# V transposed ahead of x and of the scores in a fused attention and residual kernel

## The edit

TensorE transposes V (from `kp`) at the head of a step, and each x transpose waits for ScalarE's copy of V out of the same bank. ScalarE copies V ahead of making `hi`. The K projection comes straight behind the scores and waits for the readers of the transposed x. Besides, ScalarE copies the first of y's four banks, which VectorE did, and VectorE fills `kp` ahead of its fourth `first_layer` part rather than behind it.

```diff
@@ tensor, body
-                if nxt:
-                    pe.wait_ge(x_in, 16 * (t + 2))
-                    for i in range(KT):
+                if cur:
+                    pe.wait_ge(dve_kp, t + 1)
+                    for j in range(4):
                         if not later(t) and prev:
-                            pe.wait_ge(act_k, 4 + i + 1)
+                            pe.wait_ge(act_k, 4 + j + 1)
...
+                        for g in range(4 * j, 4 * j + 4):
+                            last = pe.transpose(w_bank(j)[:, (g % 4) * P:(g % 4 + 1) * P],
+                                                kp[:, g, :, :].rearrange("p c e -> p (c e)"), ident[:, :])
+                        last.then_inc(pe_v, 1)
+                if nxt:
+                    pe.wait_ge(x_in, 16 * (t + 2))
+                    for i in range(KT):
+                        pe.wait_ge(act_v, 4 * t + i + 1)
                         for q in range(Q):
                             last = pe.transpose(w_bank(i)[...], xtok_v[...], ident[:, :])
                         last.then_inc(pe_t, 1)
                 if cur:
-                    pe.wait_ge(dve_kp, t + 1)
...  (scores, as before)
-                    for j in range(4):
-                        if nxt:
-                            pe.wait_ge(act_xtb, 4 * (t + 1) + j + 1)
-                            pe.wait_ge(dve_lo, 4 * (t + 1) + j + 1)
-                        for g in range(4 * j, 4 * j + 4):
-                            last = pe.transpose(w_bank(j)[...], kp[:, g, :, :]..., ident[:, :])
-                        last.then_inc(pe_v, 1)
                 def k_projection(*tiles):
                     def bank_free(m):
-                        pe.wait_ge(act_v, 4 * t + m + 1)
+                        pe.wait_ge(act_xtb, 4 * (t + 1) + m + 1)
+                        pe.wait_ge(dve_lo, 4 * (t + 1) + m + 1)
@@ scalar, body: the V copies go from behind x_with_bias(3) to here
+                if cur:
+                    if prev:
+                        act.wait_ge(pe_pv, 4 * t)
...
+                    for j in range(4):
+                        act.wait_ge(pe_v, 4 * t + j + 1)
+                        act.activation(vt[:, 512 * j:512 * (j + 1)], w_bank(j), ACT.Copy).then_inc(act_v, 1)
                 if nxt:
...
@@ scalar, body, at the end of prev
+                    if cur:
+                        act.wait_ge(dve_bp, 2 * (t + 1))
+                    act.wait_ge(pe_y, 4 * (t - 1) + 1)
+                    if later(t):
+                        act.wait_ge(stored[0], 16 * (t - 1))
+                    act.activation(yb_v[:, 0, :], g_bank(0), ACT.Copy).then_inc(act_y, 1)
@@ vector, body
                 if prev:
-                    for m in range(KT):
+                    for m in range(3):
                         first_layer(m)
                 if nxt:
...
                     dve.tensor_copy(kp[...], kq_v).then_inc(dve_kp, 1)
                 if prev:
+                    first_layer(3)
+                if prev:
...
-                    for b in range(Q):
+                    for b in range(1, Q):
...
                         dve.tensor_copy(yb_v[:, b, :], g_bank(b)).then_inc(dve_y, 1)
```

More of the change, by code:

```diff
@@ L208, in cond_resid_kernel @@
         pe_hilo = sem("pe_hilo")
-        act_hi, act_xtb, act_k, act_v, act_exp, act_aq, act_ahi, act_z, act_bp = (
-            sem(n) for n in ("act_hi", "act_xtb", "act_k", "act_v", "act_exp", "act_aq", "act_ahi", "act_z", "act_bp"))
+        act_hi, act_xtb, act_k, act_v, act_exp, act_aq, act_ahi, act_z, act_y, act_bp = (
+            sem(n) for n in ("act_hi", "act_xtb", "act_k", "act_v", "act_exp", "act_aq", "act_ahi", "act_z", "act_y", "act_bp"))
         dve_sub, dve_rsum, dve_inv, dve_prob, dve_turned = (
@@ L241, in chunk_before, with y_there @@
             return max((k for k in range(n) if place(k) == place(n)), default=None)
+        def y_there(eng, t, b):
+            if b == 0:
+                eng.wait_ge(act_y, t + 1)
+            else:
+                eng.wait_ge(dve_y, 3 * t + b)
         def group(a, part, col):
@@ L318, in body @@
                     for b in range(Q):
-                        sp.wait_ge(dve_y, 4 * (t - 1) + b + 1)
+                        y_there(sp, t - 1, b)
                         sp.dma_start(out[Q * (t - 1) + b], yb_v[:, b, :]).then_inc(stored[b], 16)
@@ L520, in body @@
             def body(t, r, nxt, cur, prev):
+                if cur:
+                    pe.wait_ge(dve_kp, t + 1)
+                    for j in range(4):
+                        if not later(t) and prev:
+                            pe.wait_ge(act_k, 4 + j + 1)
+                        elif not prev:
+                            pe.wait_ge(act_u, 2 * CH)
+                            pe.wait_ge(act_ul, 1)
+                        for g in range(4 * j, 4 * j + 4):
+                            last = pe.transpose(w_bank(j)[:, (g % 4) * P:(g % 4 + 1) * P],
+                                                kp[:, g, :, :].rearrange("p c e -> p (c e)"), ident[:, :])
+                        last.then_inc(pe_v, 1)
                 if nxt:
@@ L524, in body @@
                     for i in range(KT):
-                        if not later(t) and prev:
-                            pe.wait_ge(act_k, 4 + i + 1)
-                        elif not prev:
-                            pe.wait_ge(act_u, 2 * CH)
-                            pe.wait_ge(act_ul, 1)
+                        pe.wait_ge(act_v, 4 * t + i + 1)
                         for q in range(Q):
@@ L543, in body @@
                         if later(t):
-                            pe.wait_ge(dve_y, 4 * (t - 2) + j + 1)
+                            y_there(pe, t - 2, j)
                         elif prev:
@@ L554, in body @@
                         last.then_inc(pe_s, 1)
-                    for j in range(4):
-                        if nxt:
-                            pe.wait_ge(act_xtb, 4 * (t + 1) + j + 1)
-                            pe.wait_ge(dve_lo, 4 * (t + 1) + j + 1)
-                        for g in range(4 * j, 4 * j + 4):
-                            last = pe.transpose(w_bank(j)[:, (g % 4) * P:(g % 4 + 1) * P],
-                                                kp[:, g, :, :].rearrange("p c e -> p (c e)"), ident[:, :])
-                        last.then_inc(pe_v, 1)
                 def k_projection(*tiles):
                     def bank_free(m):
-                        pe.wait_ge(act_v, 4 * t + m + 1)
+                        pe.wait_ge(act_xtb, 4 * (t + 1) + m + 1)
+                        pe.wait_ge(dve_lo, 4 * (t + 1) + m + 1)
                     def part_ready(i):
@@ L639, in body @@
                         else:
-                            pe.wait_ge(dve_y, 4 * (t - 2) + b + 1)
+                            y_there(pe, t - 2, b)
                         for i in range(KT):
@@ L753, in x_with_bias @@
                                    bias=bias[:, 1, i:i + 1]).then_inc(act_xtb, 1)
+                if cur:
+                    if prev:
+                        act.wait_ge(pe_pv, 4 * t)
+                    else:
+                        act.wait_ge(st_u[1], 32)
+                    for j in range(4):
+                        act.wait_ge(pe_v, 4 * t + j + 1)
+                        act.activation(vt[:, 512 * j:512 * (j + 1)], w_bank(j), ACT.Copy).then_inc(act_v, 1)
                 if nxt:
@@ L771, in body @@
                     x_with_bias(3)
[L772 to L780, removed]
                 def k_out(m):
```

## The program it belongs to

```python
# layer 0, per sample (modulated_linear: weights scaled by a style, then normalized)
kx = modulated_linear(x, s, k_aff_w, k_aff_b, k_w, k_b).reshape(B, N, 16, 32)
q = k = v = kx
A = softmax(einsum('bnhd,bnjd->bnhj', q, k) / sqrt(32))
out = einsum('bnhj,bnjd->bnhd', A, v).reshape(B, N, F)
x = x + modulated_linear(out, s, o_aff_w, o_aff_b, o_w, o_b)
# layer 1: a low-rank layer (rank 30), its left factor decoded from the condition
U = (s @ W_dec + b_dec).reshape(B, 513, 30)
param = U @ V
x = x + einsum('bsd,bde->bse', x, param[:, :-1]) + param[:, -1][:, None]
```

## Where the time went without the edit

| what | value |
|---|---|
| time, median of 2 runs | 734.92 us (731.7 to 738.15) |
| time of the profiled execution | 730.85 us |
| its span | 729.1 us |
| granted TensorE clock | 0.975 |
| TensorE busy (matmul) | 667.5 us (92%) |
| VectorE busy | 552.7 us (76%) |
| ScalarE busy | 478.8 us (66%) |
| GpSimd busy | 167.9 us (23%) |
| chain that ended last | PE 57%, DVE 18%, DMA 10%, ACT 9% |

### Its profile

The page is one execution under the profiler, slowest core; times in us unless marked ns, Lnnn a source line. Parts: engine busy times, 40 slices in busy tenths (PEclk is TensorE's granted clock), DMA queues, the critical chain, the costliest instruction groups (busy, mean ns, idle before and its releaser), DMA issues.

```text
span 729.1 us, 19050 instructions
## 1 busy us (share of the span) xinstructions
PE 667.5 (92%) x7582; PEld 558.8 (77%) x7582; DVE 552.7 (76%) x1262; ACT 478.8 (66%) x1138; POOL 167.9 (23%) x301
## 2 busy tenths in 40 slices
PE   6998687799999999999999999999999999898766
PEld 6776466688888888888888888878887888787655
DVE  0364384697979797979797979888897979796953
ACT  2673164786959595959595958687776868692640
POOL 5104301222222213040503140312222222222020
PEclk9999978899999999999999999999999999999989
DMA  8978842727181727272726364554536282815141
GB/s 242 360 250 240 259 117 58 188 69 237 54 243 53 203 87 216 73 219 77 219 87 188 117 176 131 150 156 132 174 116 190 68 238 61 244 47 157 46 132 58
DMA packets 73816, 111.77 MB, mean 153 GB/s; under 512 B 14196, under 2 KB 39876, under 8 KB 71808
## 3 DMA queue, kind: packets, MB, share of 16 engines
q1 hardware_dynamic: 64000, 86.02, 38.4%
q0 software_dynamic: 9728, 24.54, 13.2%
HBM read 40.26 MB, written 20.97 MB: 84 GB/s over the span
## 4 chain that ended last, share of the span: by engine, by line
PE 57%; DVE 18%; DMA 10%; ACT 9%; issue 2%; SPq 2%; POOL 0%; DVEq 0%; ACTq 0%; POOLq 0%
PE Wp L600 17%; PE Wp L456 16%; DMA arena<-kp 5%; PE Gp L623 5%; DVE lo L980 4%; PE Gp L551 3%; DVE lo L998 3%; DVE arena L1083 3%; ACT hi L765 3%; DMA u_scratch<-arena 3%; PE Gp L642 3%; PE Wp L419 2%; ACT arena L786 2%; ACT arena L752 2%; PE Wp L561 2%
## 5 line engine op out<-in xcount | busy, mean ns | idle before, releaser
L365 POOL DMA_DIRECT2D arena<-arena x105 | 61.8, 596 | 331.3 <-ACT arena L786 331.1
L600 PE MATMUL Wp<-hi,w_hi 128*128 128x512 f32 x256 | 101.4, 396 | 11.7 <-DVE lo L998 6.4
L765 ACT ACTIVATE hi<-Wp,par 128x128 fp32r<-128x128 f32 x240 | 68.2, 425 | 53.0 <-PE Wp L531 53.0
L600 PE MATMUL Wp<-lo,w_hi 128*128 128x512 f32 x256 | 100.9, 394 | 0.0
L600 PE MATMUL Wp<-hi,w_lo 128*128 128x512 f32 x256 | 100.8, 394 | 0.0
L456 PE MATMUL Wp<-hi,w_hi 128*128 128x512 f32 x240 | 96.0, 400 | 2.7 <-ACT arena L780 2.7
L456 PE MATMUL Wp<-hi,w_lo 128*128 128x512 f32 x240 | 94.5, 394 | 0.0
L456 PE MATMUL Wp<-lo,w_hi 128*128 128x512 f32 x240 | 94.3, 393 | 0.0
L786 ACT ACTIVATE arena<-Wp,bias,par 128x128 f32<-128x128 f32 x240 | 86.6, 459 | 7.9 <-PE Wp L456 7.9
L809 ACT ACTIVATE hi<-arena,par 128x128 fp32r<-128x128 f32 x256 | 81.8, 406 | 7.5 <-DMA arena<-arena 6.1
L850 ACT ACTIVATE arena<-Gp 128x512 f32<-128x512 f32 x64 | 37.9, 598 | 73.0 <-PE Gp L623 66.8
(11 more groups left out here) (106 smaller groups left out, 1150.0 us busy)
## 6 DMA issues: line engine op xcount, KB each, us to landing
arena<-arena SPq DMA_DIRECT2D x263, 64.0 KB, 2.6
arena<-in_x_dram SPq DMA_DIRECT2D x16, 1024.0 KB, 5.8
out_dram<-arena SPq DMA_DIRECT2D x64, 256.0 KB, 3.4
arena<-arena POOLq DMA_DIRECT2D x249, 64.0 KB, 3.3
arena<-in_L_cond_W_dec_dram SPq DMA_DIRECT2D x64, 240.0 KB, 6.5
arena<-kp SPq DMA_DIRECT2D x30, 256.0 KB, 4.8
arena<-kp POOLq DMA_DIRECT2D x30, 256.0 KB, 5.5
u_scratch<-arena SPq DMA_DIRECT2D x4, 1024.0 KB, 8.8
```

Of the source, the lines that this page charges most:

```text
L600: last = pe.matmul(w_bank(m), a[1][:, i, m * P:(m + 1) * P], b[:, i, :], start=(i == 0 and n == 0), stop=(i == KT - 1 and n == 2))
L765: last = act.activation(hi[:, i, q * N:(q + 1) * N], w_bank(i)[:, q * N:(q + 1) * N], ACT.Copy, scale=factor(t + 1, SK, i, q))
```

## Measured

The kernel now needs 5.1% more time.

The changed kernel takes 773.14 us (median of 11 runs, 765.64 to 776.12) against 735.35 us: ratio 1.0514, 95% interval 1.0468 to 1.0561. It is 37.8 us slower, about twice the loss forecast, and above the range. The profiled execution took 773.6 us, its span is 771.8 us and its granted clock 0.944; before it was 0.975. TensorE was busy for 685.9 us (89% of the span), against 667.5 us (92%).

A forecast was written before the change was run, and what follows sets the result against it. The prediction took TensorE as nearly full and a gapless VectorE/ScalarE chain with 0.57 us of slack as deciding the step. A loss of 1.5 us in some 14 steps, 21 us on 734.92, gave 755 us, range 740 to 766.

The forecast's parts named there:

- The direction: Whole kernel: slower by over 2% at chance 0.70, within 2% at 0.21, faster by over 2% at 0.09.
- The main cause: VectorE/ScalarE chain from hi to second attended lo: starts about 2.1 us later against 0.57 us slack, 1.5 us lost a step.
- TensorE's side: Scores to O projection: K projection starts a microsecond earlier, but O's second part waits until about 383.65 instead of 382.14.
- The step that failed: O projection's second part: its later start costs 1.5 us a step, in some 14 steps 21 us.
- The step that was left out: First step: no term of its own; the forecast only had the loss recur in some 14 steps.
- The two side parts: Early kp copy and VectorE's one y copy less: touch only waits that the later scores hide anyway.
- The rival: VectorE chain: idle absorbs the 2.1 us, TensorE keeps 1.1 us in 14 steps, about 720 us; faster by over 2%: 0.09.

## Afterwards

### Why the prediction was right about the chain and wrong about the time

Forecast were 755 us (740 to 766); measured were 773.14 us. The direction and the first cause were right; two further losses were missed. Of the 42.7 us that the traces differ by, 21.5 come from the late start of the chain through hi and lo, 17.6 from steps that ran longer still, nearly all of it at TensorE's lower clock, and 5.0 from step 0.

- **The main cause, as forecast: V ahead of x starts hi late, and the chain behind hi has almost no slack.** The forecast put hi 2.1 us later (its own terms add up to 2.0: ScalarE's y copy starts near 361.2 and takes 0.6, V's copies 2.05, and hi had started at 361.87) and the loss at 1.5 us a step. Measured in the traces: hi starts 1.91 us later after the step's first transpose. The second attended lo (VectorE's part of the attended values, for the second part of the O projection) ends 1.95 us later, where it had 0.57 us to spare. A step at full clock takes 39.60 us instead of 37.95, 1.65 lost; in 13 steps 21.5 us. That this is the 21 us of the forecast has some luck in it: that sum had 14 steps of 1.5 us. The proof is in the row maxima, 2.48 us of VectorE work in that chain: without them a step of the changed kernel fell from 39.60 us at full clock to about 37.22, and its time from 773.1 to 727.7 us, as the lower clock went too, while the kernel before stayed (738.1 us, ratio 1.0023, interval 0.9979 to 1.0068). And the changed kernel with TensorE kept busy in the new waits and with step 0 in the old order, so with the late chain alone, took 754.67 us, 22.2 over the kernel before (13 to 28 by the interval).
- **TensorE's side was right about the K projection and only in part about the wait.** The forecast let the K projection start a microsecond earlier; it started 1.4 us earlier, and this only lengthened the wait ahead of the O projection. The forecast put that wait at the second part of the O projection alone. Measured are 1.84 us ahead of its first matmul, for attended hi, and 0.60 us ahead of the second part, for the second attended lo. The gain meant for TensorE does exist: with the chain shortened by the row maxima the changed order takes about 37.22 us a step, and the old order about 37.95.
- **The step that failed: a wait was priced at its own length.** The sum of the forecast, 14 steps of 1.5 us, took the O projection at the speed it had before. Behind the new waits the granted clock fell in nine of 13 steps: the O projection from its second part on took 9.77, 10.96 and 12.61 us in three successive steps, at a granted clock of 1.00, 0.89 and 0.76, with matmuls 0.427 us apart where the clock was low and 0.227 where not. With that, 13 steps took 17.6 us more than 39.60 each. With nine idle matmuls in the waits, which let nothing start earlier, 16.1 us of this went: nearly all of those steps took 39.60 us, three looked at in stretches at a clock of 1.00. So the slow matmuls came from TensorE standing still and not from the order of the work. The time of that kernel, 765.52 us in 4 runs, shows only 7.6 us of it. The Trainium skill, "TensorE: Matmul & The Clock Gate", Part 1, says that a gate passes half or all of the clock's pulses by how busy the array has lately been. The trace agrees: the O matmuls follow each other at 0.427 or at 0.227 us, and those 0.427 us apart come right behind the waits. Why the other four steps kept the full clock behind waits of the same length stays open.
- **The step that was left out: step 0.** The forecast priced steady steps alone. In step 0 the V copies write a buffer that the setup's last store still reads. Before, only the K projection stood behind that wait; after, x's transposes and the scores do too. The distance from the end of the store to the first z grew from 65.0 to 70.1 us; with step 0 alone in the old order it was 65.2. Over the traces of this case, one of each of eight kernels, it is 62.7 to 65.7 us in the five with step 0 in the old order and 68.3 to 71.4 in the three with the changed one (at 71.4 with idle matmuls in step 1, too), so the loss is there, and its 5 us are good to some 2 or 3. The time of the kernel with step 0 alone in the old order scattered too much (758 to 773 us) to show it.
- **The two side parts cost nothing, as forecast, with V in its old place.** ScalarE's copy of y's first bank and the earlier kp, alone on the kernel before, gave 734.17 us, ratio 0.9995. In the changed order they were not tried alone; the timeline leaves the y copy next to nothing there, as V's copies start 0.75 us behind the first transpose of the step and hi before, with ScalarE idle, started 0.77 us behind it.
- **The rival did not hold.** It said that idle time of VectorE would take up the delay (720 us). VectorE had next to no idle time between lo and the second attended lo (busy 16.08 of the 16.33 us from 365.24 to 381.57 in the kernel before), and nothing took the delay up.

The three losses add up to 44.1 us in the traces, less 1.7 us that the steps before had above 37.95, plus 0.5 us in the last steps: 42.9, where the spans differ by 42.7 and the medians by 37.8. The profiled execution of the kernel before was 4.5 us under its median, which is most of that last difference; that the scatter of the setup, told below, made it is likely and not shown.

### What to carry to other kernels

A gap on the busiest engine is worth filling by moved work only if that work doesn't go ahead of the start of a second chain: compare the second chain's slack at the point where the two meet (here 0.57 us between the second attended lo and the O matmul that needs it) with the delay at its start (1.9 us). Price a new TensorE wait as its length plus the matmuls behind it that may run at half clock, and test that part by putting idle matmuls into the wait. Look separately at the first step (here 5 us), where a moved operation can drag others behind a wait of the setup.

### What the runs showed of the hardware

In the changed kernel every steady step has two TensorE waits ahead of and inside the O projection, of 1.82 to 1.86 us and of 0.41 to 0.61 us, with six matmuls between them. In nine of 13 steps the granted clock fell behind them, for up to 14 matmuls, 2.85 us in the worst; in four it stayed at 1.00. So the loss went round as 0, 1.18 and 2.85 us, with one step of 1.45 between, in steps of equal work, and the lengths of the waits do not tell which step loses: 1.82 and 0.61 us were followed by a clock of 1.00, 1.84 and 0.60 us by 0.76. In the kernel before, whose three steps looked at ran at 1.00, no such wait stood ahead of the O projection in the step shown.

The setup itself scatters: in the eight traces of this case its last store ended between 102.7 and 110.5 us, whatever the kernel. In the four with an end of 104.12 us or less the granted clock of the first 40 us was 0.96 to 1.00, in the four with an end of 109.13 us or more 0.85 to 0.87. Which of the two brings the other was not tried. It is why one execution's time is a poor measure here of 5 us, and the distance between two events of one trace a better one.
